# Statistics stage: six of sixteen rows centred on GpSimd; gates with four buffers; another order of expert loads

### What does this kernel compute?

```python
# tokeniser: 2048 blocks of 16 rows of 256
w = jax.nn.softmax(jnp.einsum('bnkd,do->bnko', blocks, w_proj_w)[..., 0] + w_proj_b[0], axis=-1)
wmean = jnp.einsum('bnk,bnkd->bnd', w, blocks)
diff = blocks - wmean[:, :, None, :]
wvar = jnp.einsum('bnk,bnkd->bnd', w, diff * diff)
bmax = blocks.max(axis=2)
...
# first routed layer: 8 experts, 2 of them a token, hidden width 352, plus a shared one
scores = sigmoid(xf @ gate_w.T);  _, sel = top_k(scores + expert_bias, 2)
routed_in = xf[token] * score     # the gate multiplies the input, then up, relu squared, down
...
# second routed layer: 8 experts, 2 of them a token, hidden width 704, plus a base one
probs = softmax(xt @ gate_w);  topw, topi = top_k(probs, 2)
```

### What was edited?

In the statistics stage VectorE subtracts the mean from rows 0 to 9 alone, and GpSimd subtracts it from rows 10 to 15, once the maximum of the next tile is done. ScalarE's squares wait for both. Both gates get four buffers of the normalised tile, its transpose and PSUM, and TensorE transposes two tiles ahead of the logits. In `stage_shared0` the weights of experts 2 to 4 are loaded ahead of the first transfer of gate rows, those of 5 to 7 ahead of the second.

```diff
@@ stage_statistics
+    LOW = 6
 ...
+            def deviations(a):
+                pool.wait_ge(mean_copied, a.t + 1)
+                pool.wait_ge(peak_ready, a.t + 1)
+                pool.wait_ge(max_ready, a.at(1).t + 1 if has(a, 1) else NT)
+                rows = x[:, a.k, :].rearrange("p (k d) -> p k d", d=D)[:, BLK - LOW:BLK, :]
+                pool.tensor_tensor(out=rows, in0=rows, in1=mean[:, a.b, :].rearrange("p (a d) -> p a d", a=1).broadcast_to([P, LOW, D]),
+                                   op=ALU.subtract).then_inc(diff_low, 1)
+            over(pool, 0, NT - 1, deviations, per=XB)
+            deviations(tile(NT - 1, XB))
 ...
-                rows = x[:, a.k, :].rearrange("p (k d) -> p k d", d=D)
-                dve.tensor_tensor(out=rows, in0=rows, in1=mean[:, a.b, :].rearrange("p (a d) -> p a d", a=1).broadcast_to([P, BLK, D]),
+                rows = x[:, a.k, :].rearrange("p (k d) -> p k d", d=D)[:, 0:BLK - LOW, :]
+                dve.tensor_tensor(out=rows, in0=rows, in1=mean[:, a.b, :].rearrange("p (a d) -> p a d", a=1).broadcast_to([P, BLK - LOW, D]),
                                   op=ALU.subtract).then_inc(diff_ready, 1)
 ...
             def squares(a):
                 act.wait_ge(diff_ready, a.t + 1)
+                act.wait_ge(diff_low, a.t + 1)
@@ stage_gate
-        xn = sb("xn", [P, 2, D])
-        xt = sb("xt", [P, 2, D])
+        xn = sb("xn", [P, 4, D])
+        xt = sb("xt", [P, 4, D])
 ...
             def step(a):
                 transposes(a)
-                logits(a.at(-1))
+                logits(a.at(-2))
@@ stage_shared0
             for g in range(2):
+                for e in range(2 + 3 * g, 5 + 3 * g):
+                    early.load_weights(sp, ins, e)
                 early.load_gates(sp, g)
-            for e in range(2, E0):
-                early.load_weights(sp, ins, e)
@@ stage_moe1
-        xn, xt = sb("xn", [P, 2, D]), sb("xt", [P, 2, D])
+        xn, xt = sb("xn", [P, 4, D]), sb("xt", [P, 4, D])
 ...
-        ps_x = [ps_u[1][2], ps_m]
+        ps_x = [ps_u[1][2], ps_m, ps_u[1][0], ps_u[1][1]]
 ...
             def gate(a):
                 centre(a)
-                low_turned(a.at(-1))
+                low_turned(a.at(-2))
```

More of the change, by code:

```diff
@@ L316, in stage_statistics @@
         steps = K.sem("t_vector_steps")
+        diff_low = K.sem("t_diff_low")
         block = ctx.enter_context(nc.Block())
@@ L412, in means @@
                 wait(act, diff_ready, a.t - 1)
+                wait(act, diff_low, a.t - 1)
                 act.activation(mean[:, a.b, :], ps_mean[a.b][:, 0:D], ACT.Copy).then_inc(mean_copied, 1)
@@ L974, in stage_gate @@
         rev = sb("rev", [P, E])
-        xn = sb("xn", [P, 2, D])
-        xt = sb("xt", [P, 2, D])
+        xn = sb("xn", [P, 4, D])
+        xt = sb("xt", [P, 4, D])
         work = {n: sb(n, [P, NT, E]) for n in ("score", "left", "eq", "place", "sel1", "sel2")}
         one = {n: sb(n, [P, NT]) for n in ("top", "last", "sum", "rsum")}
-        ps_x = [ctx.enter_context(nc.psum_tensor(f"{name}ps_x{b}", [P, 512], F32)) for b in range(2)]
+        ps_x = [ctx.enter_context(nc.psum_tensor(f"{name}ps_x{b}", [P, 512], F32)) for b in range(4)]
         ps_g = ctx.enter_context(nc.psum_tensor(name + "ps_g", [P, 512], F32))
@@ L1005, in keep @@
                 K.hold(pool)
-                src = xt[:, a.b, :].rearrange("p (c m) -> p c m", c=DC)
+                src = xt[:, a.k, :].rearrange("p (c m) -> p c m", c=DC)
                 pool.tensor_copy(out=xT[:, :, ds(a.t * P, P)], in_=src).then_inc(S["kept"], 1)
-            over(pool, 0, NT, keep)
+            over(pool, 0, NT, keep, per=4)
         @block.scalar
@@ L1015, in take @@
                 act.wait_ge(S["xT_ps"], a.t + 1)
[L1016 to L1019, removed]
+                wait(act, S["g_ps"], a.t - 3)
+                wait(act, S["kept"], a.t - 3)
+                act.activation(xt[:, a.k, :], ps_x[a.k][:, 0:D], ACT.Copy).then_inc(S["xt_ready"], 1)
+            over(act, 0, NT, take, per=4)
             act.wait_ge(S["exp_in"], 1)
@@ L1028, in transposes @@
                 pe.wait_ge(S["xn_ready"], a.t + 1)
-                wait(pe, S["xt_ready"], a.t - 1)
+                wait(pe, S["xt_ready"], a.t - 3)
                 for c in range(DC):
-                    last = pe.transpose(ps_x[a.b][:, c * P:(c + 1) * P], xn[:, a.b, c * P:(c + 1) * P], K.ident[:, :])
+                    last = pe.transpose(ps_x[a.k][:, c * P:(c + 1) * P], xn[:, a.k, c * P:(c + 1) * P], K.ident[:, :])
                 last.then_inc(S["xT_ps"], 1)
@@ L1036, in logits @@
                 for c in range(DC):
-                    last = pe.matmul(ps_g[:, ds(a.t * E, E)], xt[:, a.b, c * P:(c + 1) * P], wg[:, c, :],
+                    last = pe.matmul(ps_g[:, ds(a.t * E, E)], xt[:, a.k, c * P:(c + 1) * P], wg[:, c, :],
                                      start=(c == 0), stop=(c == DC - 1))
@@ L1042, in step @@
                 transposes(a)
-                logits(a.at(-1))
-            transposes(tile(0))
-            over(pe, 1, NT, step)
-            logits(tile(NT - 1))
+                logits(a.at(-2))
+            transposes(tile(0, 4))
+            transposes(tile(1, 4))
+            over(pe, 2, NT, step, per=4)
+            logits(tile(NT - 2, 4))
+            logits(tile(NT - 1, 4))
         @block.vector
@@ L1055, in centre @@
             def centre(a):
-                wait(dve, S["xT_ps"], a.t - 1)
-                normalise(K, dve, a, xn[:, a.b, :]).then_inc(S["xn_ready"], 1)
-            over(dve, 0, NT, centre)
+                wait(dve, S["xT_ps"], a.t - 3)
+                normalise(K, dve, a, xn[:, a.k, :]).then_inc(S["xn_ready"], 1)
+            over(dve, 0, NT, centre, per=4)
             dve.wait_ge(S["g_ps"], NT)
@@ L2117, in low @@
                 K.hold(pool)
-                pool.tensor_tensor(out=plan.rows[:, ds(a.t, 1), D:2 * D], in0=xn[:, a.b:a.b + 1, :], in1=plan.rows[:, ds(a.t, 1), 0:D],
+                pool.tensor_tensor(out=plan.rows[:, ds(a.t, 1), D:2 * D], in0=xn[:, a.k:a.k + 1, :], in1=plan.rows[:, ds(a.t, 1), 0:D],
                                    op=ALU.subtract).then_inc(S["lo_ready"], 1)
-            over(pool, 0, NT, low)
+            over(pool, 0, NT, low, per=4)
             pool.wait_ge(S["g_ps"], NT)
@@ L2142, in tokens @@
                 pe.wait_ge(S["xn_ready"], a.t + 1)
-                wait(pe, S["kept"], a.t - 1)
+                wait(pe, S["kept"], a.t - 3)
                 for c in range(DC):
-                    last = pe.transpose(ps_x[a.b][:, c * P:(c + 1) * P], xn[:, a.b, c * P:(c + 1) * P], K.ident[:, :])
+                    last = pe.transpose(ps_x[a.k][:, c * P:(c + 1) * P], xn[:, a.k, c * P:(c + 1) * P], K.ident[:, :])
                 last.then_inc(S["xT_ps"], 1)
@@ L2215, in _ @@
             pe.wait_ge(K.wg_loaded, 16)
-            tokens(tile(0))
-            over(pe, 1, NT, gate)
-            logits(tile(NT - 1))
+            tokens(tile(0, 4))
+            tokens(tile(1, 4))
+            over(pe, 2, NT, gate, per=4)
+            logits(tile(NT - 2, 4))
+            logits(tile(NT - 1, 4))
             pe.wait_ge(S["kept"], NT)
@@ L2253, in high @@
                 K.hold(act)
-                act.activation(plan.rows[:, ds(a.t, 1), 0:D], xn[:, a.b:a.b + 1, :], ACT.Copy).then_inc(S["hi_ready"], 1)
+                act.activation(plan.rows[:, ds(a.t, 1), 0:D], xn[:, a.k:a.k + 1, :], ACT.Copy).then_inc(S["hi_ready"], 1)
             def take(a):
                 act.wait_ge(S["xT_ps"], a.t + 1)
-                wait(act, S["g_ps"], a.t - 1)
-                act.activation(xt[:, a.b, :], ps_x[a.b][:, 0:D], ACT.Copy).then_inc(S["xt_ready"], 1)
-                act.activation(xT[:, 0, :, ds(a.t * P, P)], ps_x[a.b][:, 0:D].rearrange("p (c m) -> p c m", c=DC),
+                wait(act, S["g_ps"], a.t - 3)
+                act.activation(xt[:, a.k, :], ps_x[a.k][:, 0:D], ACT.Copy).then_inc(S["xt_ready"], 1)
+                act.activation(xT[:, 0, :, ds(a.t * P, P)], ps_x[a.k][:, 0:D].rearrange("p (c m) -> p c m", c=DC),
                                ACT.Copy).then_inc(S["hiT_ready"], 1)
@@ L2265, in gate @@
                 take(a)
-            over(act, 0, NT, gate)
+            over(act, 0, NT, gate, per=4)
             act.wait_ge(S["exp_in"], 1)
@@ L2313, in centre @@
             def centre(a):
-                wait(dve, S["xT_ps"], a.t - 1)
-                wait(dve, S["lo_ready"], a.t - 1)
-                normalise(K, dve, a, xn[:, a.b, :]).then_inc(S["xn_ready"], 1)
+                wait(dve, S["xT_ps"], a.t - 3)
+                wait(dve, S["lo_ready"], a.t - 3)
+                normalise(K, dve, a, xn[:, a.k, :]).then_inc(S["xn_ready"], 1)
             def low_turned(a):
@@ L2321, in low_turned @@
                 K.hold(dve)
-                dve.tensor_tensor(out=xT[:, 1, :, ds(a.t * P, P)], in0=ps_x[a.b][:, 0:D].rearrange("p (c m) -> p c m", c=DC),
```

(9 more changed lines are left out.)

### What did one profiled run look like?

One profiled execution on the slowest core, in us unless ns is written; L12 is line 12 of the kernel. 1 busy time (PEld: TensorE's weight loads), 2 busy tenths in 40 slices (PEclk: granted clock), 3 DMA queues, 4 the chain that ended last, 5 costly groups with the idle time before them and its releaser, 6 DMA issues. The chain is left out here.

```text
span 1543.0 us, 31901 instructions
## 1 busy us (share of the span) xinstructions
PE 1310.8 (85%) x11302; PEld 1077.9 (70%) x11302; DVE 1079.0 (70%) x2411; ACT 713.6 (46%) x1291; POOL 494.3 (32%) x345
## 2 busy tenths in 40 slices
PE   2999898968986869985888888888887899999996
PEld 1877777856774645662566766666676789999995
DVE  6999997366886327765878777787854755665656
ACT  3666666534443207763444535444425333444442
POOL 0000000134442220015676767767633440111110
PEclk9999999988998689997999999999995999999998
DMA  5233341000000363708313122131201337999985
GB/s 221 110 131 142 124 177 39 1 0 2 1 0 20 77 184 55 174 5 200 131 66 131 65 98 97 65 130 65 99 33 58 151 148 312 417 420 419 420 343 171
DMA packets 65622, 212.22 MB, mean 138 GB/s; under 512 B 13008, under 2 KB 40496, under 8 KB 51216
## 3 DMA queue, kind: packets, MB, share of 16 engines
q1 hardware_dynamic: 62144, 201.92, 36.3%
q0 software_dynamic: 3408, 9.38, 1.6%
HBM read 174.49 MB, written 36.78 MB: 137 GB/s over the span
## 5 line engine op out<-in xcount | busy, mean ns | idle before, releaser
L462 PE MATMUL ps_mean<-x,diag 128*128 128x256 f32 x512 | 117.9, 390 | 46.6 <-ACT diag L421 46.6
L2180 PE MATMUL g_u<-g_xg,w_b 128*128 128x128 bf16 x2574 | 151.2, 220 | 1.4 <-issue 0.8
L2180 PEld LDWEIGHTS g_u<-g_xg,w_b 128*128 128x128 bf16 x2574 | 145.6, 98 | 9.1 <-issue 8.3
L1790 PE MATMUL b_ps_f<-wb,b_xb 128*128 128x512 bf16 x576 | 140.2, 391 | 12.6 <-POOL b_xb L1669 10.3
L462 PEld LDWEIGHTS ps_mean<-x,diag 128*128 128x128 f32 x512 | 98.6, 195 | 65.2 <-ACT diag L421 46.2
L2283 ACT ACTIVATE g_silu<-g_u 128x256 f32<-128x256 f32 x165 | 62.8, 384 | 165.5 <-PE g_u L2180 165.5
L1663 POOL TENSOR_TENSOR b_feat<-b_feat,b_frec 128x2048 f32<-128x2048 f32 x32 | 130.6, 4084 | 0.0
L1721 ACT ACTIVATE b_fT<-b_ps_t 128x512 f32<-128x512 f32 x128 | 69.2, 592 | 113.9 <-PE b_ps_t L1801 113.9
L2191 PE MATMUL g_d<-w_b,g_hb 128*128 128x256 bf16 x935 | 111.9, 274 | 9.6 <-DVE h L2379 8.1
L470 PE MATMUL ps_var<-x,diag 128*128 128x256 f32 x512 | 113.2, 379 | 1.7 <-ACT x L426 1.7
L1657 POOL TENSOR_TENSOR b_fold<-b_feat 128x1024 f32<-128x1024 f32 x32 | 75.2, 2349 | 116.2 <-ACT b_feat L1707 116.1
(11 more groups left out here) (272 smaller groups left out, 2976.3 us busy)
## 6 DMA issues: line engine op xcount, KB each, us to landing
w_b<-expert_words SPq DMA_DIRECT2D x40, 2176.0 KB, 8.3
x<-in_x SPq DMA_DIRECT2D x16, 2048.0 KB
b_whole<-in_f_words SPq DMA_DIRECT2D x16, 1224.0 KB, 7.5
expert_words<-b_halves SPq DMA_DIRECT2D x32, 612.0 KB, 3.5
e_grow<-gates SPq DMA_DIRECT2D x4, 2048.0 KB, 16.4
g_xr<-slots SPq DMA_DIRECT2D x39, 130.0 KB, 9.7
slots<-zero SPq DMA_DIRECT2D x1, 4992.0 KB, 25.6
w_b<-expert_outputs SPq DMA_DIRECT2D x8, 512.0 KB, 8.4
```

The costliest lines, as they stand in the source:

```text
L462: last = pe.matmul(ps_mean[a.b][:, 0:D], diag[:, a.k, k * P:(k + 1) * P], x[:, a.k, k * D:(k + 1) * D], start=(k == 0), stop=(k == BLK - 1))
L1790: last = pe.matmul(out[:, cols], xb[:, a.b, xh, c * P:(c + 1) * P], wb[:, wh, j, c, cols], start=(i == 0), stop=(i == len(parts) - 1))
L2180: last = pe.matmul(ps_u[n.b][i][:, j * SB:(j + 1) * SB], w(c0, P), x(xh, kc), start=(m == 0), stop=(m == len(parts) - 1))
```

### How fast was the old version?

| | before |
|---|---|
| median of 3 runs, us | 1544.05 (1543.28 to 1549.05) |
| the profiled execution's own time, us | 1544.74 |
| its span, us | 1543.0 |
| TensorE busy, us | 1310.8 (85%) |
| VectorE busy, us | 1079.0 (70%) |
| ScalarE busy, us | 713.6 (46%) |
| GpSimd busy, us | 494.3 (32%) |
| mean granted TensorE clock | 0.95 |

### What was predicted before the run?

VectorE was taken to set the pace of the statistics stage. The sum was 1544 + 13 (statistics) - 11 (loads) - 4 (gates) = 1542 us, given as 1540 for partial exclusion, between 1507 and 1550.

### Did it help?

The kernel now needs 0.84% more time.

The changed kernel took 1557.87 us (median of 6 runs, 1553.93 to 1562.31) against 1544.29 us before (6 runs, 1543.28 to 1549.05); the ratio is 1.0084, with a 95% interval of 1.0062 to 1.0105.

The account below looks back on a forecast made before the run.

Parts of the forecast that it names:

- The mechanism: Statistics stage: GpSimd's subtraction waits for VectorE's ten rows, then VectorE's next logits wait some 2.5 us for GpSimd.
- statistics term: Statistics stage: a tile takes 2.5 less 1.66, about 0.85 us more, 13 us over 15 tiles.
- sum of 1542: Whole kernel, in us: 1544, plus 13 for the statistics stage, less 11 for the loads, less 4 for the gates.
- allowance for a partial exclusion: Statistics stage: GpSimd might block VectorE only partly, so 1540 us instead of 1542; with no blocking, 1509 us.
- way to a slower kernel: Statistics stage: GpSimd's six rows take 3.1 us, all stopping VectorE; the stage grows by 21 us, time 1550 to 1553.
- other parts: Loads and gates: the new load order gives 11 us, the first gate 1 us, the second gate 3 us.

### Why was the prediction wrong?

**The main cause.** VectorE and GpSimd did not work at the same time on these operands. GpSimd's six rows waited 2.66 us for VectorE's ten, and then the first of VectorE's next logits (the products of the rows with a weight vector) waited 3.24 of the 3.29 us that the six rows take. The move saved VectorE 1.60 us a tile and cost it 3.24, so a tile took 17.21 us instead of 15.57. As VectorE set the pace of the statistics stage, its 16 tiles grew by 26.8 us, and put into the kernel before by itself the move made it 26.8 us slower (1571.72 against 1544.96 us). When GpSimd wrote a scratch tensor for even longer instead, after the same waits and with the squares waiting for it, this wait was gone, TensorE set the pace at 14.1 us a tile, and the kernel took 1530.29 us in a single execution; so it is GpSimd's reading beside VectorE's that costs, not its late end. Nor does it hang on a tensor that both touch: in the first attention of the kernel before, an addition of two SBUF tensors took 1.08 us beside a GpSimd operation on other tensors, and 0.42 without. When GpSimd took three rows instead of six, the wait was 1.61 us and the time 1560.03 us.

The Trainium skill says so in "SBUF — State Buffer", section "Who interferes with whom": a VectorE instruction with two SBUF inputs contends with a GpSimd instruction that reads SBUF, not with one that only writes it. The table of the same page's section "Summary: rules for kernel authors" adds that the second of such a pair to issue is fully blocked until the first has finished. The traces agree with both: 2.66 us blocked on GpSimd's side, 3.24 us on VectorE's, and none beside the writes. They add that the logit, a multiply with a sum in one custom instruction, counts as such an instruction.

**The mechanism: right.** The prediction expected this exclusion, GpSimd waiting for the ten rows and the next logits for GpSimd, from an operation before the change whose 0.41 us became 0.81 beside GpSimd. That operation reads one SBUF tensor, and the prediction carried it over to operations that read two. It expected the statistics stage to grow.

**The size of the statistics term: wrong, and this is the step that failed.** The prediction gave GpSimd 2.7 us for 1536 elements, from 3.62 us for 2048 in another operation, and had VectorE lose some 2.5 us of them: 2.5 less 1.66, 0.85 us a tile, 13 us over 15 tiles. Measured were 3.29 us for the six rows, 3.24 us lost, 1.60 us saved, 1.64 us a tile, 26.8 us in all 16 tiles. At 2.14 ns an element the six rows ran slower than the 1.77 ns of the row that was taken; with three rows it was 2.17 ns (1.67 us for 768). The row taken was GpSimd's fastest per element among its two-input operations: in the same trace of the kernel before, GpSimd's `b_fold<-b_feat` took 2.35 us for 1024 elements, 2.29 ns each, which would have made the six rows 3.5 us, an estimate. With 26.8 us for 13 the prediction's sum of 1542 becomes 1556 us. "GPSIMD Engine Reference" of the Trainium skill, section 3.1, has 4497 ns for a two-input operation of 2048 elements; scaled to 1536 that is an estimate of 3.4 us, close to the 3.29 us of the trace.

**The allowance for a partial exclusion: wrong.** It took 2 us off the sum and held the range open down to 1507 us. The exclusion was whole to within 0.05 us a tile (3.24 of 3.29 us).

**The way to a slower kernel: the right one, still too small.** The prediction named a slower GpSimd, worked out with 3.1 us for the six rows, all lost, 1.4 us a tile and 1550 to 1553 us; the measured tile grew by 1.64 us, and the time was 1557.87.

**The other parts: nearly right.** The new order of the loads, weights ahead of gate rows, was to give 11 us and gave 12.5: the first expert's scaling waited 0.32 us where it had waited 12.75. The second gate, with four buffers, was to give 3 us and gave 4.1. The first gate was to give 1 us and gave 0.2: until its last product TensorE runs at a granted clock of 0.50, 1.2 GHz, and is busy for 19.4 of 20.0 us before and 19.1 of 19.7 us after; VectorE's last normalisation starts 3.5 us earlier in the stage and nothing comes of it.

**Not foreseen.** The second attention, which the change does not touch, took 2.9 us longer in the changed kernel, with a granted clock of 0.87 and 0.85 over its last 74 us where it had been 0.92 and 0.89; the same happened with the statistics put back. With GpSimd's rows taken out and the rest of the change kept, the kernel took 1533.4 us, 11.6 us less than before, with that loss in it. Why the clock is lower there stays open.

### What carries over to other kernels?

Before a part of a VectorE instruction goes to GpSimd, count the SBUF inputs on both sides: where both read two, as here, their times add up, and the move can pay only if GpSimd is the faster of the two or VectorE has idle time under it. Here a row cost 0.27 us on VectorE and 0.55 us on GpSimd, and VectorE was hardly ever idle. Two inputs are not the only case: a normalisation that reads one SBUF tensor took 0.81 us beside GpSimd instead of 0.41. Take the speed of an engine from an operation of the same shape or from its slowest like, not from its fastest row. And split a change of several parts by the cuts of the trace: here gains of 12.5 and 4.1 us were hidden under a loss of 26.8.

### What did the runs show of the hardware?

- A wait of VectorE for GpSimd's reads shows as the length of the instruction that waits, not as idle time: one logit of 3.66 us among fifteen of 0.42, and "0.0" in the idle column.
- Five clears by GpSimd, 6.7 us in a row, left VectorE's two-input instructions at their length (2.82 us, 421 ns).
- An addition that reads one input from PSUM kept its 0.40 us under a GpSimd operation that reads SBUF; one that reads both from SBUF took 1.08 us there and 0.42 us without.
- GpSimd's speed on two-input operations of f32 is not one number: 1.77 ns an element in one, 2.29 in another, 2.14 and 2.17 ns in the subtraction of this change, with its wait for VectorE taken off.
- The new gates and loads came with a lower mean clock in a later stage that was not changed (0.87 and 0.85 instead of 0.92 and 0.89), and with 2.9 us more there, in both kernels that have them; why is open.
